# Second attention's output projection, third normalisation and router logits taken into the attention's own steps

**Trace summary.** How to read it: one execution, slowest core, us unless ns; L and a number is a source line. 1 busy time by engine, 2 the same in 40 slices (tenths; PEclk the granted TensorE clock), 3 DMA queues, 4 the chain that set the end, 5 groups by cost and what they waited for, 6 DMA issues and landing times.

```text
span 671.0 us, 9399 instructions
## 1 busy us (share of the span) xinstructions
PE 565.8 (84%) x2950; PEld 284.9 (42%) x2950; DVE 416.7 (62%) x949; ACT 260.3 (39%) x389; POOL 125.8 (19%) x180
## 2 busy tenths in 40 slices
PE   3778879989985699999999999965167999999987
PEld 1455445667652233333333332354043444444456
DVE  1777696887779887877777872055789222222223
ACT  1332323343430066666666668631023322322211
POOL 1245164334442300000000000034112000000031
PEclk9798898999996689999999999955579999999979
DMA  7172125345610011121111113000000011221002
GB/s 295 38 295 86 52 86 154 113 129 168 175 61 23 26 33 33 33 63 33 33 52 42 31 31 135 0 1 0 1 0 0 0 67 67 91 107 66 0 0 64
DMA packets 31011, 45.03 MB, mean 67 GB/s; under 512 B 3064, under 2 KB 27264, under 8 KB 29824
## 3 DMA queue, kind: packets, MB, share of 16 engines
q1 hardware_dynamic: 30256, 40.76, 19.2%
q10 hardware_dynamic: 720, 3.83, 1.6%
HBM read 35.26 MB, written 9.12 MB: 66 GB/s over the span
## 4 chain that ended last, share of the span: by engine, by line
PE 37%; issue 27%; DVE 22%; DMA 5%; SPq 4%; ACT 3%; POOL 2%; DVEq 0%; POOLq 0%; ACTq 0%
PE PS L1511 6%; PE PS L1805 5%; PE PS L1790 5%; PE PS L1678 5%; PE PS L1547 5%; DMA high<-mask_rows 4%; DVE low L1196 3%; PE PS L2011 2%; DVE nmax L983 2%; PE PS L1587 1%; SPq L436 1%; SPq L434 1%; PE PS L1592 1%; SPq L438 1%; PE PS L1815 1%
## 5 line engine op out<-in xcount | busy, mean ns | idle before, releaser
L1196 DVE TENSOR_REDUCE low<-PS 128x1 f32<-128x400 f32 x256 | 139.7, 569 | 26.3 <-PE PS L1678 23.5
L854 ACT ACTIVATE high<-PS 100x1024 f32<-100x1024 f32 x128 | 124.9, 1024 | 36.0 <-PE PS L1790 36.0
L1678 PE MATMUL PS<-high 125*128 125x400 bf16 x256 | 89.8, 360 | 14.3 <-DVE low L1196 8.9
L1805 PE MATMUL PS<-high 100*32 100x256 f32 x1024 | 81.0, 390 | 0.9 <-ACT low L844 0.6
L1790 PE MATMUL PS<-high 128*128 128x512 bf16 x256 | 77.7, 385 | 1.1 <-ACT high L854 0.9
L1455 DVE TENSOR_TENSOR high<-PS,high 128x512 f32<-128x512 f32 x40 | 27.7, 692 | 77.2 <-PE PS L1970 77.2
L1511 PE MATMUL PS<-low 128*128 128x512 f32 (+1 forms) x128 | 55.9, 585 | 5.8 <-ACT low L758 5.3
L1678 PEld LDWEIGHTS PS<-high 125*128 125x128 bf16 x256 | 25.4, 99 | 77.4 <-DVE low L1196 36.9
L917 ACT ACTIVATE high<-PS 128x512 f32<-128x512 f32 x40 | 23.9, 597 | 69.3 <-PE PS L1966 69.3
L1547 PE MATMUL PS<-low 128*128 128x256 f32 (+1 forms) x208 | 49.8, 387 | 0.0
L750 ACT ACTIVATE low<-PS 128x512 f32<-128x512 f32 x48 | 27.2, 596 | 45.4 <-PE PS L1532 45.4
(11 more groups left out here) (212 smaller groups left out, 760.3 us busy)
## 6 DMA issues: line engine op xcount, KB each, us to landing
low<-in_experts_dram SPq DMA_DIRECT2D x8, 1080.0 KB, 5.0
low<-in_ctx_tiles_dram SPq DMA_DIRECT2D x8, 832.0 KB, 5.4
low<-in_ctx_cols_dram SPq DMA_DIRECT2D x8, 800.5 KB, 4.5
high<-k_parts SPq DMA_DIRECT2D x32, 150.0 KB
high<-q_parts SPq DMA_DIRECT2D x32, 96.0 KB
high<-in_mask_head_dram ACTq DMA_DIRECT2D x1, 2400.0 KB, 13.0
k_parts<-high SPq DMA_DIRECT2D x8, 300.0 KB, 2.4
k_parts<-high SPq DMA_DIRECT2D x8, 200.0 KB, 2.7
```

Source lines behind the costliest of these rows:

```text
L854: nc.scalar.activation(probs8[0:TP, h % 8, :], ST[h % 2][0:TP, :], ACT.Exp).then_inc(P_ready, 1)
L1196: nc.vector.tensor_reduce(nm[p][:, at:at + 1], ring.bank(k)[:, 0:TAIL], AX.X, ALU.max, negate=True).then_inc(ring_drained, 1)
L1678: nc.tensor.matmul(claim(ring)[:, 0:TAIL], qaug[p][0:RN, pair, r, 128 * q:128 * q + 128], kaug[p][0:RN, pair, :], start=True, stop=True).t ...
L1805: last = nc.tensor.matmul(PV[32 * j:32 * j + 32, :], vaug[p][:, t, h, :], probs8[0:TP, slot, at:at + S], start=t == 0, stop=t == 3)
```

**Starting point.**

| what | before |
|---|---|
| median time of three runs | 671.67 us |
| the profiled execution: its time, its span | 672.68 us, 671.0 us |
| TensorE busy in the span | 565.8 us (84%) |
| VectorE, ScalarE, GpSimd busy | 416.7, 260.3, 125.8 us |
| second attention, from the first transposed scores to the last transposes back | 237.97 to 435.96 us |
| first of the four operations that split a batch's maxima starts | 230.10, 254.42, 279.42 us |
| granted TensorE clock, 250 to 300, 435 to 450, 450 to 480 us | 1.00, 0.64, 0.50 |
| one maximum on VectorE (L1196) | 569 ns, 256 of them |

**Reference program.**

```python
x = x + tanh(g_xattn[0]) * L0_xattn(layernorm(x), ctx)        # one wide attention head, 1601 keys
x = x + tanh(g_ffn[0]) * L0_ffn(layernorm(x))                 # ternary weights, rounded activations
# second attention: 16 heads of 8, the mask leaves the last 400 keys in play
x = x + tanh(g_xattn[1]) * (softmax(mask(q k / sqrt(8))) v @ w_o + b_o)
# mixture of 8 experts: top-2 gating with 64 slots per batch and expert
t = layernorm(x)
logits = t @ router_w
dispatch, combine = top2(softmax(logits), 64)
hidden = gelu(dispatch(t) @ w0) * (dispatch(t) @ w1)
x = x + tanh(g_ffn[1]) * combine(hidden @ wo)
```

**Modification.** The separate stage behind the second attention goes. Its steps run in the bodies of the second attention, through one PSUM bank set aside (bank 7): during body b the transposes back, attention transposes and output projection of batch b-1 and the token transposes and router logits of batch b-2. The ring of score units shrinks from three banks to two. VectorE's division writes the tile that TensorE transposes, so ScalarE's copy goes; GpSimd adds the scaled bias and takes over the third normalisation's subtraction and scaling. After the last body the last batch's steps run one after another. In the first stage, the second score block of round 0 goes to other banks than the first; statistics of the other batches, the ternary unpacking and parts of the mask check move behind the evictions of their round; two memsets and 20 matmuls on constants go ahead of the first tokens; and both mask transfers are issued ahead of round 0.

```diff
             def bank(self, k):
-                return RING[(k + self.off) % 3]
+                return bank[k % 2]
...
             def behind(self, k):
-                return 1 if k < 2 else 2
+                return 1
 
         class Ramp:
...
+        def post(b, what):
+
+            if isinstance(b, int) and b == 0:
+                return 1 + ("max",).index(what)
+            if isinstance(b, int) and b == 1:
+                return 2 + STEPS[2:].index(what)
+            if isinstance(b, int) and b == B - 1:
+                return 7 * b - 7 + (STEPS[0:5] + STEPS[6:]).index(what)
+            if isinstance(b, int) and b == B:
+                return 7 * b - 8 + (STEPS[0:5] + ("out", "tokens7", "logits7")).index(what)
+            return 7 * b + (STEPS.index(what) - 7)
+
+        POSTS = 7 * B
...
+            def fold(b):
+
+                x2t = x_sb[:, ds(2 * b, 2), :]
+                nc.gpsimd.tensor_tensor(x2t, x2t, gbo.unsqueeze(1).to_broadcast([128, QT, D]), ALU.add).then_inc(x2b_ready, 1)
+
+            def normalise3(b, tally):
+
+                pool.wait_ge(x3_stats, b + 1)
+                var = tally.mark(nc.gpsimd.tensor_tensor(ve3[:, :], mv3[:, :, 1], eps[:, 0:QT], ALU.add))
+                tally.mark(nc.gpsimd.tensor_tensor(x3c, x_sb[:, ds(2 * b, 2), :], mv3[:, :, 0].unsqueeze(2).to_broadcast([128, QT, D]), ALU.subtract))
+                pool.wait_ge(tally.sem, var)
+                tally.link(nc.gpsimd.tensor_tensor(rstd3[:, :], ve3[:, :], neghalf[:, 0:QT], ALU.pow))
+                scale = rstd3[:, :].unsqueeze(2).to_broadcast([128, QT, D])
+                nc.gpsimd.tensor_tensor(pool_slot[:, :], zero_col, zero_col, ALU.add)
+                nc.gpsimd.tensor_tensor(xn_all[:, ds(2 * b, 2), :], x3c, scale, ALU.mult).then_inc(xn3_saved, 1)
+                nc.gpsimd.tensor_tensor(xn3, x3c, scale, ALU.mult).then_inc(xn3_ready, 1)
+
             pool.wait_ge(flag_ready, 1)
...
-                        spread(2 * i + p, p, True)
-
-
-            late = Tally(pool, pool_late)
+                        spread(2 * i + (p + 2), p, True)
+                        fold(2 * i + (p + 1))
+                        normalise3(2 * i + p, fast)
+                fold(B - 1)
+                normalise3(B - 2, fast)
+                normalise3(B - 1, fast)
+
+
             pool.wait_ge(attn_ready, NT)
             nc.gpsimd.iota(iota_slot, pattern=[[1, E * CAP]], base=0, channel_multiplier=0,
                            allow_small_or_imprecise_dtypes=True).then_inc(gconst_ready, 1)
...
                     if not known or b >= 1:
                         act.wait_ge(O_filled, b)
-                    drain_probs(b, 0, b, 1, 0, 2)
+                    drain_probs(b, 0, b, 1)
                 if not known or b < B - 1:
                     drain_proj(b + 1, 1 - p)
                 if not known or b < B:
-                    drain_probs(b, 0, b, 1, 2, 3)
-                    softmax(b, 1)
+                    if not known or b >= 1:
+                        softmax(b, 1)
                     keys(b)
 
             drain_proj(0, 0)
             act.wait_ge(rest_loaded, 16)
             nc.scalar.activation(bq_scaled[:, :], bq_col, ACT.Copy, scale=DH ** -0.5).then_inc(bq_ready, 1)
             act.wait_ge(bq_ready, 1)
-            round_(0, 0)
             act.dma_start(maskB, mask_tail.rearrange("p (t k) -> p t k", t=NT)).then_inc(maskB_loaded, 16)
             act.dma_start(maskA, mask_head.rearrange("p (t k) -> p t k", t=NT)).then_inc(maskA_loaded, 16)
+            round_(0, 0)
             for b in range(1, 3):
                 round_(b, b % 2)
             with act.Fori(1, B // 2 - 1) as i:
...
+            def drain_aoT(n):
+                act.wait_ge(post_filled, n + 1)
+                nc.scalar.activation(aoT, side[:, 0:S], ACT.Copy).then_inc(post_drained, 1)
+
+            def drain_tokens(n):
+                act.wait_ge(post_filled, n + 1)
+                nc.scalar.activation(xn3T, side[:, 0:S], ACT.Copy).then_inc(post_drained, 1)
+
+            def drain_logits(n, b):
+                act.wait_ge(post_filled, n + 1)
+                nc.scalar.activation(logits[:, ds(QT * b, QT), :], side[:, 0:QT * E].rearrange("p (t e) -> p t e", e=E),
+                                     ACT.Copy).then_inc(post_drained, 1)
...
                 def drain(b, g):
                     act.wait_ge(PV_filled, 4 * b + (g + 1))
                     if g == 0 and not (isinstance(b, int) and b == 0):
-                        backs = 2 if isinstance(b, int) and b == B - 1 else PER_STEP * 8 + 2
-                        act.wait_ge(ring_filled, Ring(b).base + backs)
+                        act.wait_ge(post_filled, post(b, "back1") + 1)
                     nc.scalar.activation(headsT[:, g, :], PV, ACT.Copy).then_inc(heads_ready, 1)
...
+                        if h == 1 and prev2:
+                            drain_tokens(post(b, "tokens"))
+                        if h == 3 and prev2:
+                            drain_logits(post(b, "logits"), b - 2)
+                        if h == 9 and prev:
+                            drain_aoT(post(b, "aoT"))
...
                 u = 2 * b + q
                 dve.wait_ge(S_filled, u + 1)
-                nc.vector.tensor_reduce(nmax[:, ds(u, 1)], S_ps, AX.X, ALU.max, negate=True).then_inc(max_done, 1)
+                src = S_next if isinstance(u, int) and u == 1 else S_ps
+                nc.vector.tensor_reduce(nmax[:, ds(u, 1)], src, AX.X, ALU.max, negate=True).then_inc(max_done, 1)
 
...
-                    for k in range(2):
-                        nc.vector.memset(kaug_words[k], ONES).then_inc(consts2_ready, 1)
+                    maximum(0, 1)
                 if prev:
                     drain_rest(b - 1, 1, b, 0)
                 if prev2:
...
                     dve.wait_ge(rest_loaded, 16)
-                    dve.wait_ge(rstd_ready, 2)
-                if prev:
-                    gate(b - 1)
-                    residual1(b - 1)
                 if cur:
                     drain_rest(b, 0, b, 1)
                 if prev2:
                     drain_xnC(b - 2)
+                if prev:
+                    gate(b - 1)
+                    residual1(b - 1)
...
                 if prev:
                     quantise(b - 1)
                 if known and b == 1:
+                    check(0)
+                    check(1)
+                if known and b == 2:
                     check(2)
                     check(3)
-                if known and b == 2:
                     check_counts()
 
             dve.wait_ge(gates_ready, 1)
...
+            def split_max(n, p):
+
+                dve.wait_ge(post_filled, n + 1)
+                src = side[0:H, 0:S]
                 fast.link(nc.vector.tensor_copy(nmpart[p][:, 0, :], src))
-                nc.vector.tensor_tensor(nmres, src, nmpart[p][:, 0, :], ALU.subtract).then_inc(ring_drained, 1)
-                dve.wait_ge(ring_drained, n + 1)
+                nc.vector.tensor_tensor(nmres, src, nmpart[p][:, 0, :], ALU.subtract).then_inc(post_drained, 1)
+                dve.wait_ge(post_drained, n + 1)
                 fast.link(nc.vector.tensor_copy(nmpart[p][:, 1, :], nmres))
                 nc.vector.tensor_tensor(nmpart[p][:, 2, :], nmres, nmpart[p][:, 1, :], ALU.subtract).then_inc(nm_ready, 1)
 
...
+            def residual3(n, b, tally):
+
+                dve.wait_ge(post_filled, n + 1)
+                dve.wait_ge(x2b_ready, b + 1)
+                x2t = x_sb[:, ds(2 * b, 2), :]
+                nc.vector.scalar_tensor_tensor(x2t, side[:, 0:S].rearrange("p (t d) -> p t d", d=D), gates[:, 1:2], x2t,
+                                               ALU.mult, ALU.add).then_inc(post_drained, 1)
+                dve.wait_ge(post_drained, n + 1)
+                nc.vector.memset(dve_slot[:, :], 0.0)
+                for q in range(QT):
+                    m = tally.mark(nc.vector.bn_stats(statsB[:, q, :], x_sb[:, ds(2 * b + q, 1), :].rearrange("p a d -> p (a d)")))
+                dve.wait_ge(tally.sem, m)
+                nc.vector.memset(dve_slot[:, :], 0.0)
+                for q in range(QT):
+                    last = nc.vector.bn_aggr(mv3[:, q, :], statsB[:, q, :])
+                last.then_inc(x3_stats, 1)
 
             dve.wait_ge(flag_ready, 1)
             general = dve.value_load(flag[0:1, 0:1])
...
+                def divide(n, p, q):
+                    dve.wait_ge(post_filled, n + 1)
+                    o = side.rearrange("p (h e) -> p h e", e=32)
                     fast.link(nc.vector.reciprocal(rden[q], o[:, :, DH]))
-                    dst = attn[:, ds(2 * b + q, 1), :].rearrange("p a (h d) -> p (a h) d", d=DH)
+                    dst = ao[p][:, q, :].rearrange("p (h d) -> p h d", d=DH)
                     nc.vector.tensor_tensor(dst, o[:, :, 0:DH], rden[q].unsqueeze(2).to_broadcast([128, H, DH]),
-                                            ALU.mult).then_inc(ring_drained, 1)
```

(181 more changed lines are left out.)

180 lines of the change are left out of this document (47 added, 133 removed).

**Estimate beforehand.** The prediction took TensorE as the attention's full engine (49.03 of 50 us busy) and summed 671.7 - 22.5 (vanished stage) + 11 (attention's cost) - 10 (first stage) = 650 us, range 640 to 661.

**Outcome.** The kernel now needs 1.5% less time.

The kernel takes 663.33 us after the change (median of four runs, 662.48 to 663.85) against 672.81 us before it on the same chip: a ratio of 0.9849, interval 0.9816 to 0.9882. It is faster by 9.5 us, less than half of the 21.7 us that were forecast, and lies outside the forecast range of 640 to 661 us.

The account below looks back on a forecast made before the run.

Parts of the forecast that it names:

- The vanished stage: Between second attention and routing: of the separate stage's 34.6 us, 12 us stay for the last batch and 22 to 23 go.
- The first stage: Round 0: VectorE's statistics, unpacking and memsets leave the path, second scores issue early, about 9 us; with warm-up, together 10 us.
- the warm-up: First stage: the warm-up gives about 1 us, counted within the 10 us gained there.
- The ring: Second attention: with one ring bank fewer, TensorE stalls behind VectorE's third residual and statistics, perhaps 0.4 us a batch, 3 us.
- The moved matmuls: Second attention: work moved onto TensorE, four transpose pairs' worth per batch at full clock, about 1.1 us, 8 us over seven batches.
- the 4 us that it added to the vanished stage: Last batch before routing: GpSimd's doubled scaling, preceding batch's tokens on the side bank and later routing constants add about 4 us.
- The rival of the forecast: Two-bank ring and single side bank: TensorE waits about 0.3 us in each of 128 steps, 38 us, ending near 688; slower 0.04.

**Why the prediction was right in direction and wrong in size.**

**Main cause.** The kernel is 9.5 us faster (672.81 to 663.33 us, where 650 was forecast) because the separate stage between attention and routing, at half clock, is gone: from the last division to routing it is 11.6 us instead of 36.0, 24.5 us less. The attention pays 16.3 us of that back, for the moved work and for the PSUM bank taken from the ring. The edits of the first stage, counted on for 10 us, give nothing: with all of them undone and only the moved steps kept the kernel took 663.82 us. Most of them win about 5 us together, and one, a new order of evictions in every round, loses as much: with that order alone put back it took 658.32 us.

**The vanished stage: right.** The forecast said that 12 us would stay and 22 to 23 go. By its own bounds, from the first attention transposes to routing, 10.9 us stayed (454.22 to 465.14) of 34.7, and 23.7 went.

**The first stage: the step that failed.** The forecast took VectorE's 9 us in round 0 (statistics of later batches, unpacking, memsets, the wait for the second scores) as gone from the path, and the mask check as moved "in places with more room". Neither held. The second maximum does start 9.3 us earlier, but the statistics then stand in front of the next one, which starts at 33.94 us against 34.01. The check's two folds still hold VectorE on the chain (2.58 and 1.42 us, behind round 1's quantisation instead of in front of its second maximum), and its second half went from round 1 to the same engine at the end of round 2. There the lead over the kernel before falls from 7.4 to 3.5 us. The first maximum of all starts 2.3 us earlier (15.15 against 17.40), where the forecast had 1 us for the warm-up; that too is used up by the start at 33.94. With the new order of evictions put back and all other edits kept, what is left of the 10 us is 3.6 us by the first split against the trace of before, and 5.5 us by the medians against the kernel with all first-stage edits undone.

**The eviction order: not in the sum at all.** The change also puts the evictions of a round ahead of its gate and residual, in every round, and the forecast gave that no price. With that order alone put back the kernel took 658.32 us, and a lead of 3.7 us over the kernel before held from round 4 to the ramp; with it, the three rounds from the third to the sixth took 0.8 to 0.9 us longer each than before, since VectorE idles 0.62 us for TensorE's token transposes which the residual used to cover, and comes later to the work that GpSimd waits for. Moving an eviction earlier in an engine's queue only helps if its data is there. At the ramp the new order has cost 4.5 us, 1.7 of them in this trace where the granted clock fell to 0.50.

**The ring: a term with the right sign, too small.** The forecast put 0.4 us a batch, 3 us, on TensorE stalling behind VectorE's third residual with one bank fewer. With the ring of the kernel before cut to two banks and nothing else changed, the attention grew by 8.0 us and the kernel took 680.51 us against 673.62; TensorE's idle time in 120 us rose from 4.12 to 9.23 us, and it is 9.00 us after the change. The stall behind the residual came about as forecast, 0.51 us in one batch of the trace; the forecast left out the one behind the split of the maxima, 0.86 us in the same batch. Elsewhere in that batch no unit of scores waits for a maximum. The Trainium skill (Perfetto Trace Analysis, Identifying Performance Opportunities) says that the same gap repeating on the engine that should be saturated can mean that there isn't enough SBUF or PSUM for the next tile. This trace agrees, with 7.3 us of waits for the maxima in ten pieces, where three banks had none.

**The moved matmuls: near the 8 us, in part by luck.** The forecast put 8 us on them: it read a pair of transposes of 0.42 us (437.86 us) as taken at the low clock, and counted four such pairs at full clock as 1.1 us a batch. But the granted clock was 1.00 there, and a pair at 0.50 took 0.70 us. In the attention's stream the pairs take 0.37 us each, the projection 0.66 and the logits 0.54, together 1.94 us a batch. What they cost in the end is less sure. The attention's 16.3 us less the ring's 8.0 leave 8.3 us, and leaving out half of the moved matmuls gave 4.4 us back, but these numbers overlap. Up to the last split of the maxima the attention grew by 12.7 us; the ring alone cost 8.0 there and half of the matmuls 3.7, so both in full would make 15.4. Behind the last split it grew by 3.5 us, where the ring alone cost nothing and half of the matmuls 0.7. There the last batch's transposes back wait in the one side bank behind the logits of the batch before: from the last eviction of the heads to the last division's reciprocal it is 3.8 us (449.80 to 453.58) instead of 1.3 (435.18 to 436.49). The forecast had this wait among the 4 us that it added to the vanished stage.

**What stays open.** The chain of waits books 1.94 us a batch on the moved steps, 12.7 us in all, more than the 8.3 us left beside the ring: part of their time replaces waiting that would be there without them. And the ring cut in the kernel before still carried the transposes back, which the side bank takes after the change, so that its 8.0 us needn't be the same there. Nor does one trace fix an attention to the microsecond: in three kernels with the same code for it, the kernel after and the two with parts of the first stage put back, it took 222.65, 222.26 and 220.27 us. The division of the 16.3 us between ring and matmuls is known to perhaps 3 us. The 2.4 us that routing to the end became shorter go with the clock: from 643 to 651 us the granted clock was 0.57 in the kernel before, and it stayed at 1.00 from 487 to 659 us after the change. In the other kernel without such a fall, the one with the eviction order put back, routing to the end also took 196.1 us; in the three others, whose clock fell twice, 197.4 to 197.6.

**The rival of the forecast** (TensorE waits 0.3 us in each of 128 steps, 688 us) had the right mechanism: the waits came, but 4.9 us more idle in 120 us are some 1.1 us a batch and not 4.8, because the long ones sit at two places of a batch and not in each step.

**What to carry to other kernels.**

When a stage is folded into another one, price what it takes away there as well as the work: a PSUM bank taken from a ring cost little in the even stretches here, and a stall at each place where the draining engine does something longer; in the kernel before that alone made the attention 8.0 us longer. An operation deferred in an engine's queue is off the path only if the next thing behind it is not waited for, so follow the engine's queue to the next operation that others wait for. When an edit reorders a loop's body, price it per round: 0.8 us or more in each of a few rounds, and what followed from them, ate what the first round had won.

**What was not expected of the hardware.**

A VectorE operation on 128x2 elements took 2.53 us. In the timeline of a steady round after the change, VectorE's reciprocal of the same shape just before it took 0.17 us:

```profile
132.49 0.17 DVE L1052 RECIPROCAL qscale<-amax 128x2 f32<-128x2 f32 x1
...
135.25 0.23 DVE L1054 TENSOR_SCALAR dscale<-amax,rest_sb 128x2 f32<-128x2 f32 x1
```

GpSimd's timeline in the same stretch:

```profile
132.51 0.94 POOL L615 TENSOR_TENSOR high<-high 128x400 bf16<-128x400 f32 x1
133.39 1.80 POOL L595 MEMSET high<- 100x2048 f32 x1
135.25 0.21 POOL L596 MEMSET high<- 100x64 f32 x1
```

The multiplication between those two VectorE rows runs from 132.69 to 135.22 us and ends within 0.03 us of the end of GpSimd's large memset (135.19). Later, where no such memset follows, it took 0.79 us (from 193.94) and ended at 194.73, 0.03 us from the end of GpSimd's operation at 193.76 (0.94 us). Before the change it took 2.52 us in a steady round as well, so it is no part of the difference. The Trainium skill (Advanced Engine Details and Errata, VectorE Performance Modes) says that VectorE's second SBUF port is shared with GpSimd, so that "GPSIMD instructions and 2p Vector instructions will interfere/block eachother"; the trace agrees as far as it goes, with this operation held and the reciprocal and the maxima beside it not. No run here took GpSimd's work away.

The price of a small matmul step follows the granted clock. A pair of transposes took 0.42 us at 437.86 us in the kernel before, where the clock was still 1.00 (the 0.64 of 435 to 450 us is a mean over its fall), 0.37 us in the attention's stream at 1.00, and 0.70 us at 470.08 us at 0.50. The table of stretches of the kernel before shows the two clocks, between the GpSimd count and the DMA share:

```profile
436.00:438.00 2.00, 0.53 (x6) 0.32 (x4) 1.05 (x5) 0.71 (x2) 0.67 (x2) 1.00 0.03 8
470.00:473.00 3.00, 1.72 (x6) 1.22 (x6) 0.73 (x5) 0.39 (x1) 1.79 (x3) 0.50 0.00 0
```

It hardly follows the columns written: the router logits write eight columns per matmul and still cost 0.54 us, against 0.66 us for the projection's 128 columns. Each of the four weight loads of either took 0.19 us.
